# Weight remainders moved from GpSimd to VectorE, a norm written as product and addition, late preparations placed in the drain

### Which function is being tuned?

```python
# layer 0, attention: queries of two heads and two kinds for each of 8 groups
q = _ln(_fp8_linear_pertensor(ln_out, wq, ...).reshape(b, s, g, hpg, d), qln_w, qln_b)
qx = _ln(_fp8_linear_pertensor(ln_out, wqx, ...).reshape(b, s, g, hpg, d), qxln_w, qxln_b)
core, xout = _gqa(q, k, v), _gqa(qx, kx, vx)           # softmax over 256 and over 64 keys
x = x + _div_clamp_fp8(concat([core, xout]), proj_smooth) @ wproj.T * scale
# layer 0, experts: w1 and w3 of 8 experts and the shared one ("up", 9 x 256 x 256 values)
h = silu(rin @ w1[e].T) * (rin @ w3[e].T); out = h @ w2[e].T
# layer 1, attention
q = _qdq(x) @ _qdq(wq).T + bq                           # _qdq: whole numbers of -127 to 127 times a scale
out = _qdq(o) @ _qdq(wp).T + bp
```

### Which lines change?

There are three parts. The subtraction `up - up_high` moves from GpSimd to VectorE, between the maxima and the probabilities of steps 9 to 17. GpSimd's norm becomes `q * rstd + shift` in place of `(q - mean) * rstd`; the shift, `-mean * rstd`, is computed by VectorE for every group of queries, behind GpSimd's power. The work for the third and fourth layer moves from steps 10 to 13 to steps 14 to 17, and ahead of the probabilities; the transposition of the rounded weights moves from step 14 to 16 and their copy from 16 to 17. One group of keys is made half a step later, and ScalarE copies a new group's product out ahead of the weighted output and the transposed probabilities.

```diff
-    MADE_AT = (-1, -1, -1, 1, 4, 6, 9, 13, 17)
+    MADE_AT = (-1, -1, -1, 1, 5, 6, 9, 13, 17)
...
# GpSimd, turn_normalised(m)
-            pool.wait_ge(q_rstd_ready, TT * (m + 1))
+            pool.wait_ge(q_shift_ready, m + 1)
             wait(pool, qT_done, 2 * (m - 1))
             for j in range(4):
                 cols = slice(j * HD, (j + 1) * HD)
-                last = nc.gpsimd.tensor_scalar(q_norm[:, s, 0, cols], q_raw[:, s, 0, cols], q_stats[:, s, 0, j, 1:2],
-                                               q_rstd[:, s, 0, j:j + 1], ALU.subtract, ALU.mult)
+                last = nc.gpsimd.tensor_scalar(q_norm[:, s, 0, cols], q_raw[:, s, 0, cols], q_rstd[:, s, 0, j:j + 1],
+                                               q_shift[:, s, j:j + 1], ALU.mult, ALU.add)
...
# ScalarE, step n
+            for m in placed(MADE_AT, 2 * n):
+                turn_raw(m)
             for i in placed(WEIGHTED_AT, n):
                 over_smooth(i)
             if head(n):
                 probabilities_out(n)
-            for m in placed(MADE_AT, 2 * n):
-                turn_raw(m)
...
# VectorE
+        def turn_shifts(m):
+            s = m % 2
+            dve.wait_ge(q_rstd_ready, TT * m + 1)
+            if m:
+                wait(dve, q_norm0_ready, m - 2)
+            nc.vector.scalar_tensor_tensor(out=q_shift[:, s], in0=q_stats[:, s, 0, :, 1], scalar=-1.0,
+                                           in1=q_rstd[:, s, 0], op0=ALU.mult, op1=ALU.mult).then_inc(q_shift_ready, 1)
...
         tops(0)
+        turn_shifts(1)
+        turn_normalised(1)
         probabilities(0)
-        turn_normalised(1)
...
         for n in range(LAST):
             if head(n + 1):
                 tops(n + 1)
+            if n == 0:
+                turn_shifts(2)
             for i in placed(WEIGHTED_AT, n - ROUNDED_LATER):
                 output_rounded(i)
             for m in placed(STATISTICS_AT, n):
                 for t in range(TT):
                     turn_statistics(m, t)
+            beside(n)
             if head(n + 1):
                 probabilities(n + 1)
+            for m in placed(STATISTICS_AT, n):
+                turn_shifts(m)
             for m in placed(NORM_AT, n):
                 turn_normalised(m)
-            beside(n)
...
-    HIGH_STEP, CONSTANTS_STEP, LOW_STEP = 4, 8, 10
-    WHOLE_STEPS, DIAGONAL_STEP, OWN_STEP, TRANSPOSE_STEP, COPY_STEP = (10, 11), 12, 13, NH - 2, NH
+    HIGH_STEP, CONSTANTS_STEP, LOW_STEP = 4, 8, 9
+    WHOLE_STEPS, DIAGONAL_STEP, OWN_STEP, TRANSPOSE_STEP, COPY_STEP = (14, 15), 16, 17, NH, NH + 1
...
# up_lows leaves GpSimd's beside and layers, and enters VectorE's beside
-            nc.gpsimd.tensor_tensor(up_low[i], up[:, i], up_high[i].bitcast(F32), ALU.subtract
-                                    ).then_inc(up_low_ready, 1)
+            nc.vector.tensor_tensor(up_low[i], up[:, i], up_high[i].bitcast(F32), ALU.subtract
+                                    ).then_inc(up_low_ready, 1)
...
+            if 0 <= step - LOW_STEP < NE:
+                up_lows(step - LOW_STEP)
```

More of the change, by code:

```diff
@@ L129, in attention_layer0 @@
     q_rstd = sb("q_rstd", [128, 2, TT, 4])
-    q_shift = sb("q_shift", [128, 4])
+    q_shift = sb("q_shift", [128, 2, 4])
     kxT = sb("kxT", [128, G, SC])
@@ L353, in first_queries_normalised @@
                 last = nc.scalar.activation(q_norm[:, 0, 0, cols], ps_q[:, 0, cols], ACT.Identity,
-                                            scale=q_rstd[:, 0, 0, j:j + 1], bias=q_shift[:, j:j + 1])
+                                            scale=q_rstd[:, 0, 0, j:j + 1], bias=q_shift[:, 0, j:j + 1])
             last.then_inc(q_first_ready, 1)
@@ L645, in vector @@
         context_shifts()
-        first_query_shifts()
+        turn_shifts(0)
         key_statistics(0)
@@ L1152, in beside @@
                 masks()
-            if 0 <= step - LOW_STEP < NE:
-                up_lows(step - LOW_STEP)
         def layers():
-            for i in range(NH + 3 - LOW_STEP, NE):
-                up_lows(i)
             for t in range(TT):
@@ L1359, in own_products, with up_lows @@
             last.then_inc(own_ready, 1)
+        def up_lows(i):
+            if i == 0:
+                for done, count in queries_free[1]:
+                    dve.wait_ge(done, count)
+                dve.wait_ge(up_high_ready, 16)
+                dve.wait_ge(moe_in, MOE_IN)
+            nc.vector.tensor_tensor(up_low[i], up[:, i], up_high[i].bitcast(F32), ALU.subtract
+                                    ).then_inc(up_low_ready, 1)
         def value_blocks():
```

### Where does the old version spend its time?

The page is one execution under the profiler, slowest core; times in us unless marked ns, Lnnn a source line. Parts: engine busy times, 40 slices in busy tenths (PEclk is TensorE's granted clock), DMA queues, the critical chain, the costliest instruction groups (busy, mean ns, idle before and its releaser), DMA issues.

```text
span 206.0 us, 3541 instructions; the slowest of 8 cores (200.8 to 206.0 us)
## 1 busy us (share of the span) xinstructions
PE 171.3 (83%) x1098; PEld 148.0 (72%) x1098; DVE 145.0 (70%) x515; ACT 112.0 (54%) x334; POOL 75.3 (37%) x99
## 2 busy tenths in 40 slices
PE   4759499596985979999994579999799999998771
PEld 4617387396785979999993358978789976787660
DVE  6397838359882599597999996637797846386571
ACT  2233976558675758897945356673355563442310
POOL 2943604518809089246499800004100202000500
PEclk9957979999998799999999856999999999999996
DMA  4999999920089954900000000000000000000001
GB/s 124 293 336 323 359 180 165 253 92 0 3 197 307 282 207 150 297 16 3 0 5 0 0 0 0 2 3 0 0 2 3 0 0 3 0 0 0 3 2 51
DMA packets 6040, 18.85 MB, mean 91 GB/s; under 512 B 1725, under 2 KB 3462, under 8 KB 5254
## 3 DMA queue, kind: packets, MB, share of 16 engines
q0 software_dynamic: 2016, 10.75, 19.2%
q1 hardware_dynamic: 3862, 7.85, 13.0%
q10 hardware_dynamic: 144, 0.03, 0.1%
HBM read 20.46 MB, written 0.26 MB: 101 GB/s over the span
## 4 chain that ended last, share of the span: by engine, by line
PE 57%; DVE 18%; ACT 7%; POOL 5%; DMA 5%; issue 5%; SPq 0%; DVEq 0%; ACTq 0%; POOLq 0%
PE ps L694 7%; PE ps L1721 6%; PE ps L826 5%; DMA a_w_kx<-in_w_kx 5%; PE ps L799 5%; PE ps L785 4%; PE ps L1736 4%; DVE a_q_stats L518 4%; POOL a_q_norm L248 3%; PE ps L828 3%; PE ps L57 3%; PE ps L839 2%; DVE a_p L610 2%; ACT a_q_raw L346 2%; PE ps L703 2%
## 5 line engine op out<-in xcount | busy, mean ns | idle before, releaser
L1118 POOL TENSOR_TENSOR late_rstd<-late_mv,minus_half 128x1 f32<-128x1 f32 x6 | 3.6, 594 | 68.4 <-DVE late_mv L1389 68.4
L238 POOL TENSOR_TENSOR a_q_rstd<-a_q_var,minus_half 128x8 f32<-128x8 f32 x8 | 13.6, 1696 | 38.7 <-DVE a_q_var L522 38.7
L248 POOL TENSOR_SCALAR a_q_norm<-a_q_raw,a_q_stats,a_q_rstd 128x128 f32<-128x128 f32 x32 | 26.0, 823 | 0.8
L377 ACT ACTIVATE a_p<-ps,a_top 128x256 f32<-128x256 f32 x32 | 15.3, 479 | 20.1 <-DVE a_top L601 20.1
L799 PE MATMUL ps<-kT,a_qT 128*128 128x256 f32 x64 | 22.0, 429 | 4.3 <-ACT a_px L379 4.3
L600 DVE TENSOR_REDUCE a_top<-ps 128x1 f32<-128x256 f32 x32 | 13.4, 419 | 12.8 <-PE ps L800 12.3
L57 PE MATMUL ps<-ident 128*128 128x128 f32 x120 | 18.0, 306 | 2.6 <-POOL ident L256 2.6
L57 PEld LDWEIGHTS ps<-ident 128*128 128x128 f32 x120 | 17.0, 220 | 3.1 <-POOL ident L256 2.6
L694 PE MATMUL ps<-w_q,xs_q 128*128 128x256 f32 x128 | 18.4, 298 | 0.8 <-ACT a_q_raw L346 0.8
L694 PEld LDWEIGHTS ps<-w_q,xs_q 128*128 128x128 f32 x128 | 16.6, 199 | 3.3 <-issue 2.3
L1721 PE MATMUL ps<-w_q,xs_q 128*128 128x256 f32 x100 | 17.0, 295 | 1.3 <-issue 1.3
(11 more groups left out here) (246 smaller groups left out, 429.1 us busy)
## 6 DMA issues: line engine op xcount, KB each, us to landing
w_q<-in_w_q POOLq DMA_DIRECT2D x8, 512.0 KB, 17.4
late_up<-in_up SPq DMA_DIRECT2D x1, 2304.0 KB, 10.5
w_q<-in_up POOLq DMA_DIRECT2D x1, 2304.0 KB, 11.9
a_w_out<-in_w_out POOLq DMA_DIRECT2D x1, 2048.0 KB, 30.6
late_down<-in_down SPq DMA_DIRECT2D x1, 1152.0 KB, 13.7
a_w_k<-in_w_k POOLq DMA_DIRECT2D x2, 512.0 KB, 10.3
a_w_kx<-in_w_kx SPq DMA_DIRECT2D x1, 1024.0 KB, 10.7
a_w_v<-in_w_v POOLq DMA_DIRECT2D x2, 512.0 KB, 12.1
```

The source lines that it names most:

```text
L238: nc.gpsimd.tensor_tensor(q_rstd[:, s].rearrange("p t j -> p (t j)"), q_var[:, s].rearrange("p t j -> p (t j)"), minus_half[:, 0:4 * TT], ...
L248: last = nc.gpsimd.tensor_scalar(q_norm[:, s, 0, cols], q_raw[:, s, 0, cols], q_stats[:, s, 0, j, 1:2], q_rstd[:, s, 0, j:j + 1], ALU.subt ...
L377: nc.scalar.activation(p[:, s, t], ps[:, 2 + t, 0:S], ACT.Exp, bias=top[:, s, t, 0:1], accum_out=total[:, s, t, 0:1])
```

### How fast was the old version?

| | before |
|---|---|
| time, median of 3 | 208.47 us (208.38 to 208.59) |
| profiled execution, its own time | 207.82 us |
| its span, slowest core | 206.0 us (all cores: 200.8 to 206.0) |
| TensorE matmul busy | 171.3 us, 83% |
| VectorE busy | 145.0 us, 70% |
| ScalarE busy | 112.0 us, 54% |
| GpSimd busy | 75.3 us, 37% |
| share of the chain that ended last: TensorE, VectorE, ScalarE, GpSimd | 57%, 18%, 7%, 5% |
| granted clock from 102 to 112, 112 to 122, 122 to 132, 132 to 142 us | 1.00, 0.75, 0.73, 1.00 |
| TensorE busy in the same four stretches of 10 us | 7.09, 6.05, 10.00, 9.68 us |
| VectorE busy in them | 9.76, 9.68, 7.63, 3.94 us |
| GpSimd busy in them | 9.83, 5.57, 0.00, 0.57 us |

### Faster or slower?

New time over old: 0.9403, so faster.

| | before | after |
|---|---|---|
| time, median | 208.43 us (208.38 to 208.59) | 196.01 us (196.0 to 196.47) |
| ratio to the kernel before, 95% interval | | 0.9403 (0.9384 to 0.9421) |
| span of the profiled execution, slowest core | 206.0 us (core 7) | 194.2 us (core 0; its page says 194.0) |
| span of core 7 | 206.0 us | 192.9 us |
| VectorE, GpSimd busy, each on its slowest core | 145.0, 75.3 us | 142.6, 54.1 us |

A forecast was written before the change was run, and what follows sets the result against it. TensorE was taken to set the pace while fed, with VectorE's chain starving it beside GpSimd's subtractions. 11.7 - 1.2 - 2.0 - 1.5 = 7.0 us gained, giving 201.5 us, 198.5 to 205.5 in 8 of 10 cases.

The forecast's parts named there:

- 11.7 us back: From 104.14 us to the last head's scores: without GpSimd's overlapping subtractions these scores come at 116 instead of 127.68, 11.7 us earlier.
- 1.2 of them lost to VectorE's load: Last loop steps: VectorE's work comes to 4.0 us a step, 0.4 above TensorE's 3.6, losing 1.2 us over three steps.
- bounded by 0.69 us: Moved subtractions: VectorE takes each at no more than the 0.69 us of its 128x512 one from PSUM.
- The clock's part: Loop's end before the change: TensorE starves and its clock falls; with its feed intact a step takes 3.6 us.
- a charge of 2 us: Drain: VectorE gets four subtractions and both preparations, about 7 us, against waits near 6 us; 2 us charged.
- The fear that it would starve TensorE there and halve the clock: Drain: loaded VectorE starves TensorE, half clock lengthens the 11 us drain; with early shifts 210 us; slower had chance 0.08.
- a charge of 1.5 us for the shift: Earlier steps: VectorE's shift waits behind GpSimd's power, costing about 1 and 0.7 us in steps 4 and 5; 1.5 charged.
- priced at nothing: GpSimd's norm: whether product and addition shorten its 0.82 us no row shows, so nothing was counted.
- "a little": Earlier steps: the new order of ScalarE's copies may return a little, within the 1.5 us charge.

### Why the time came out below the forecast

The forecast was 201.5 us, in a range from 198.5 to 205.5; measured were 196.01. Three stretches are compared here: the early one, from the first head's scores to those of the 13th, the loop's end, from there to the last head's scores, and the drain behind it.

The main cause of the 12.4 us: GpSimd's nine subtractions of 128x512 values, 1.3 us each in one burst of 11.4 us, held up VectorE. With this one part alone in the kernel before, the loop's end took 15.4 us in place of 22.2 (means of all cores; on core 7, the slowest before, 15.4 in place of 23.5), and the kernel 202.24 us against 208.05. Put back alone into the changed kernel it lengthened the loop's end from 12.5 to 18.4 us and the kernel from 196.01 to 200.23, with four of VectorE's norms of 128 elements at 5.00 us together in place of 1.11. These are full stops behind one GpSimd instruction, not a slower rate: a scaling of 64 elements and one of 256 took nearly the same 1.2 us, while maxima read from PSUM kept their 0.41 us. The Trainium skill, page "SBUF — State Buffer", section "Who interferes with whom", states that `tensor_scalar` can enter a mode that contends with GpSimd, that the loser "fully blocks", and that `tensor_reduce` never contends on trn2. By that rule, the trace agrees for the scalings beside the subtractions, for these maxima, and for a reduction of 128x512 values in SBUF in the middle of a burst, which took 0.67 us against 0.68 behind it. The traces do not agree with it for GpSimd's own norms of 128x128 values, which take 0.8 us each: VectorE's scalings of 256 elements that began beside them in the kernel before took 0.35 to 0.46 us.

Point by point:

- *Loop's end: 11.7 us back, 1.2 of them lost to VectorE's load, 10.5 net.* Right in mechanism and near in size: on core 7, from whose rows it was worked out, 23.5 us became 12.5, 11.0 net; the mean of all cores fell from 22.2 to 12.5, 9.6 net, since six of the eight had needed only 21.5 to 21.8. A subtraction on VectorE was bounded by 0.69 us and took 0.68 to 0.69. The clock's part was in the sum through rows at full clock: on core 7 the same matmuls kept TensorE busy 16.6 us at a mean granted clock of 0.78 and 12.3 us at 1.00.
- The late weights' place is a second, smaller part of this. With their preparation alone back in steps 10 to 13 the loop's end took 15.2 us in place of 12.5 and the kernel 198.92 us. The two parts singly give 5.9 and 2.6 us of the 9.6. The rest fits their overlapping: a subtraction on GpSimd also stopped the weights' scale and rounding, on core 7 the scale for 1.11 us in place of 0.17; that is argued, not shown.
- *Drain: a charge of 2 us.* Sign right, mis-sized: 12.1 us became 13.0, a charge of 0.9, and it came with the four subtractions alone (with them back on GpSimd the drain took 12.1 us again). VectorE was busy 5.2 us of the drain before and 12.5 after, so its waits took nearly all that was moved there. The fear that it would starve TensorE there and halve the clock did not come true: the granted clock stayed 1.00.
- *Earlier steps: a charge of 1.5 us for the shift.* This is the step that failed. It came out as a gain of 3.4 us (72.4 to 69.1 us over the early stretch, means of all cores), and the 4.9 us between charge and gain are most of the 5.4 us by which the forecast gain of 7.0 missed the 12.4. That the shift costs was no error, and 1.5 us was rather too little: with the new norm and its shift alone the kernel became slower, 209.22 us, ratio 1.0052 (1.0032 to 1.0071), with VectorE standing 0.7 us at most shifts, and the scores of the 4th to the 9th head lost 3.3 us. What failed is what stood against it in the sum: two things that I had named and priced at nothing or "a little".
- The first is the new order. ScalarE copies a new group's product ahead of two other copies, and TensorE's transposition starts without its wait of 2.2 us and without the clock's fall behind it; with this order and the keys' half step alone put back the kernel took 202.12 us, ratio 0.9731 against 0.9403, and the early stretch 73.4 us in place of 69.1. The trace of before had the row for it, TensorE idle 2.21 us behind ScalarE's copy at 65.72; it never entered my sum.
- The second is the shorter norm. With `(q - mean) * rstd` alone put back an instruction took 856 ns in place of 497, the early stretch 70.9 us in place of 69.1, and the kernel 201.02 us, ratio 0.9629 (0.9528 to 0.9729). The first transposition behind the first scores waits for this norm, 2.11 us before and 0.95 after, and before the clock fell behind that wait on five of the eight cores: from the first head's scores to the second's it took 12.7 us in the mean before and 10.5 after.
- These two don't add. The norm and its shift together cost 1.2 us of the early stretch with the old orders and gave 1.8 with the new ones; the new orders gave 4.3 us with the new norm and 1.5 with the old. A reading that fits is that the orders take away waits between the 5th and the 7th head, behind which the shift's cost there vanishes; that is argued, not shown. Nor do the times of the parts put back one by one add up: 4.2, 2.9, 5.0 and 6.1 us make 18.2, more than the 12.4 of all together.

Left open: how the 4.3 us divide between ScalarE's order and the keys' half step, since they were put back together. The trace suggests 1.4 us for the keys (between the scores of the 4th and the 5th head, around the place where they are made) and most of the rest for ScalarE's order (3.6 us between the 5th and the 7th). VectorE's own new order was not taken away in any run of the changed kernel; with the new norm and ScalarE's old order, the early stretch took 73.6 us with VectorE's old order and 73.4 with its new one, so there it was worth next to nothing. Open too is why the time lost 5.0 us with the norm's subtraction put back, where the early stretch of cores 0 to 3 lost 1.8; the time is that of the slowest core, and in the kernel before the clock's fall behind the first wait cost single cores 1.7 us more than others (13.4 against 11.7 us), which may be a part of it.

### What carries over to other kernels?

A burst of large subtractions on GpSimd with both inputs in SBUF is priced by what it does to VectorE: each of them can hold one VectorE instruction for its whole length, so nine of 1.3 us cost VectorE more than the 0.69 us each that it needs to do them itself. When a diff also reorders copies out of PSUM, look in the trace for TensorE's idle time behind that very copy, with the clock's fall behind it, before calling the reordering small. Read such a stretch on all cores: the slowest core took 23.5 us for it where most took 21.7. Parts of a change that meet in one pipeline should be forecast together: here one part cost 1.2 us alone and gave 1.8 beside another.

### What did the hardware show beyond expectation?

GpSimd's `tensor_scalar` over 128x128 fp32 values with two columns as operands took a mean of 823 to 856 ns as subtraction and product and 480 to 500 ns as product and addition, the 497 and the 856 in kernels that differ in nothing else. On VectorE four of the first form took 1.11 us together. Of GpSimd's instructions only one kind stopped VectorE. On all cores of the kernel before, VectorE's scalings of 128x256 values took 0.35 us beside the power of 128x8 values (1.6 to 1.8 us long), 0.35 to 0.46 us beside the norms of 128x128 (0.8 us long) and 1.16 to 1.22 us beside the subtractions of 128x512 (1.3 us long). Whether the size of the operands, their number or the operation makes the difference, no run separates.
